# A mask by a select of GpSimd, expert shares by broadcast DMA, and early weight fetches

## The edit

The order of the 128 positions in a block becomes that of memory (token, then head), so that the causal mask inside a diagonal block is a plain triangle. TensorE no longer adds a mask product to each diagonal block; GpSimd overwrites the masked probabilities of the phase's two diagonal blocks with zero before it subtracts. The routing weights are no longer split into three bfloat16 parts and spread over 64 partitions by a product with `sel`: they are turned in float32, in two steps for 8 tiles, stored to DRAM, and read back by DMAs that broadcast one row to 64 partitions, into a ring of four. In the last stage the weights of the first eight tiles are fetched between the scatters, one after every fourth.

```diff
 def score_piece(p, slot, ph, j):
-                    ins = pe.matmul(out, k2[0:KAUG, slot, key, :], q2[0:KAUG, slot, t, :], start=False, stop=key < t,
+                    ins = pe.matmul(out, k2[0:KAUG, slot, key, :], q2[0:KAUG, slot, t, :], start=False, stop=True,
                                     skip_group_check=True)
-                    if key == t:
-                        ins = pe.matmul(out, identb, mask_kq, start=False, stop=True, skip_group_check=True)
...
 def pack(dst, slot, lo, half):
-                return dst[lo:lo + HD, slot, :, half * 64:half * 64 + 64].rearrange("p t (h x) -> p t h x", x=TT)
+                return dst[lo:lo + HD, slot].rearrange("p t (x i) -> p t i x", x=TT)[:, :, half * 8:half * 8 + 8, :]
...
 def low_part(p, ph):
                 pool.wait_ge(probs, 3 * p + 5)
+                big = PHASES[ph][0]
+                ends = prob[:, ph % PBUFS, :].rearrange("p (n c) -> p n c", c=P)[:, big:PT + 1:PT - big, :]
+                pool.affine_select(ends, ends, [[0, 2], [1, P]], ALU.is_ge, 0.0, 0, -1).then_inc(masked, 1)
+                pool.wait_ge(masked, p + 1)
                 pool.tensor_tensor(prob_l[:, ph % PBUFS, :], prob[:, ph % PBUFS, :], prob_h[:, ph % PBUFS, :],
                                    ALU.subtract).then_inc(low_probs, 1)
...
 # projection stage
-            def turn_parts(c):
-                pe.wait_ge(parts_ready, c + 1)
-                for k in range(RC):
-                    out = psR[0:PARTS * NE, :].bitcast(BF16)[:, k * P:(k + 1) * P]
-                    ins = pe.transpose(out, parts[:, c * RC + k].rearrange("p a b -> p (a b)"), identb)
-                ins.then_inc(parts_turned, 1)
+            def turn_shares(h):
+                if h % 2 == 0:
+                    pe.wait_ge(share_ready, h // 2 + 1)
+                else:
+                    pe.wait_ge(cw_ready, h)
+                for k in range(RC // 2):
+                    ins = pe.transpose(psR[0:NE, k * P:(k + 1) * P], v[:, h * RC // 2 + k, :], ident[:])
+                ins.then_inc(shares_turned, 1)
...
-                split_parts(step, dve, [parts[:, k, j, :] for j in range(PARTS)], v[:, k], t[:, k])
...
+                sp.dma_start(cw_d[:, c * RC * P:(c + 1) * RC * P], cw[:, c * RC * P:(c + 1) * RC * P]).then_inc(cw_stored[c], 16)
...
 # first expert stage: the sync engine, then TensorE and VectorE
+            for i in range(NP_ * BLOCKS):
+                r, c = i // NP_, i % NP_
+                if c == 0 and r % 2 == 0:
+                    sp.wait_ge(cw_stored[r // 2], 16)
+                if i >= SHARES:
+                    j = i - SHARES
+                    sp.wait_ge(hid_ready, j // NP_ * NC + j % NP_ + 1)
+                for e in range(2):
+                    sp.dma_start(share[64 * e:64 * e + 64, i % SHARES, :],
+                                 cw_d[2 * c + e:2 * c + e + 1, tokens(r)].broadcast_to([64, TB])).then_inc(share_loaded[i % SHARES], 16)
+                if i == NP_:
+                    sp.dma_start(wide(xs_d), wide(blank_rows)).then_inc(blanked, 16)
...
-                if c < NP_:
-                    ins = pe.matmul(psC[:, n % 2, :], sel[:, c, :], cwT[:, tokens(r)], start=True, stop=True)
...
+                    i = n // NC * NP_ + c
+                    dve.wait_ge(share_loaded[i % SHARES], 32 * (i // SHARES + 1))
                     dve.wait_ge(prod_ready, n + 1)
-                    dve.tensor_tensor(hid[:, n % 2, :], prod[:], psC[:, n % 2, :], ALU.mult).then_inc(hid_ready, 1)
+                    dve.tensor_tensor(hid[:, n % 2, :], prod[:], share[:, i % SHARES, :], ALU.mult).then_inc(hid_ready, 1)
...
 # last stage, sorting: GpSimd
                 for k in range(TILES):
                     pool.indirect_dma_start(xs_d[:], bass.IndirectOffsetOnAxis(ap=slot[:, k:k + 1], axis=0), rows[:, k, :],
                                             None).then_inc(sorted_, 16)
+                    if k == 3:
+                        pool.wait_ge(hot_ready, 4)
+                    if k % 4 == 3:
+                        j = k // 4
+                        pool.indirect_dma_start(w[:, j, :], None, w_rows[:], bass.IndirectOffsetOnAxis(ap=w_row[:, j:j + 1], axis=0)
+                                                ).then_inc(w_loaded[j], 16)
...
 # last stage, experts: GpSimd
-            for j in range(TR):
-                fetch(j)
```

More of the change, by code:

```diff
@@ L34 @@
 PAIRS = HEADS // 2
-PARTS = 3
 MPARTS = 2
@@ L242, in _, with attention_block @@
             evict(NG - 1)
-def attention_block(nc, xh, xl, wq, wk, wv, identb, causal, mask_kq, row_mask, vd, od, aug, x, bias, o, o_loaded):
+def attention_block(nc, xh, xl, wq, wk, wv, identb, causal, row_mask, vd, od, aug, x, bias, o, o_loaded):
     with ExitStack() as ctx:
@@ L272, in attention_block @@
         split_high, split_low = sem("split_high"), sem("split_low")
+        masked = sem("masked")
         score_ps, probs, low_probs, pv_done = sem("score_ps"), sem("probs"), sem("low_probs"), sem("pv_done")
@@ L658, in turn_v @@
                     for t in range(PT):
-                        src = vd[tile * P + h * GROUP_TOK + t * TT:tile * P + h * GROUP_TOK + (t + 1) * TT, :].rearrange("x (i d) -> i x d", i=HEADS)
+                        src = vd[tile * P + h * GROUP_TOK + t * TT:tile * P + h * GROUP_TOK + (t + 1) * TT, :].rearrange("x (i d) -> x i d", i=HEADS)
                         sp.dma_start(vp[:, slot + h, t, 0:2 * HD], src).then_inc(v_loaded[slot // 2], 16)
@@ L664, in store_outs @@
                 for idx in range(4 * n, 4 * n + 4):
-                    dst = od[g * GROUP_TOK + ORDER[idx] * TT:g * GROUP_TOK + (ORDER[idx] + 1) * TT, :].rearrange("x (i d) -> i x d", i=HEADS)
+                    dst = od[g * GROUP_TOK + ORDER[idx] * TT:g * GROUP_TOK + (ORDER[idx] + 1) * TT, :].rearrange("x (i d) -> x i d", i=HEADS)
                     sp.dma_start(dst, outs[:, s % 2, idx, :]).then_inc(o_stored[s % 2][n], 16)
@@ L733, with projection_block @@
 RC = 8
-def projection_block(nc, x, xT, wp, od, ident, identb, half, norm_sems, o_first, o_loaded, loads, cwT, wgate, gbias, lower4):
+def projection_block(nc, x, xT, wp, od, ident, identb, half, norm_sems, o_first, o_loaded, loads, cw, cw_d, cw_stored, wgate, gbias, lower4):
     NE, TOPK, SCALE = 16, 4, 2.5
@@ L754, in projection_block @@
         den = sb("den", [P, TILES])
-        parts = sb("parts", [P, TILES, PARTS, NE], BF16)
         psT, psY, psX, psR = pst("psT", [P, 2, KC * P]), pst("psY", [P, 2, 512]), pst("psX", [P, 512]), pst("psR", [P, 512])
@@ L758, in projection_block @@
         weights_loaded, logits, scored, steps, ranked = sem("weights_loaded"), sem("logits"), sem("scored"), sem("steps"), sem("ranked")
-        parts_ready, parts_turned, cw_ready = sem("parts_ready"), sem("parts_turned"), sem("cw_ready")
+        share_ready, shares_turned, cw_ready = sem("share_ready"), sem("shares_turned"), sem("cw_ready")
         measured, gathered, var_ready, rstd_ready, stat_ready, norm_ready, norm_turned, evicted = norm_sems
@@ L778, in _ @@
             sp.wait_ge(weights_loaded, 16 * len(loads))
+            for c in range(CHUNKS):
+                sp.wait_ge(cw_ready, 2 * c + 2)
+                sp.dma_start(cw_d[:, c * RC * P:(c + 1) * RC * P], cw[:, c * RC * P:(c + 1) * RC * P]).then_inc(cw_stored[c], 16)
         @block.tensor
@@ L810, in route @@
                 if c:
-                    pe.wait_ge(cw_ready, c)
+                    pe.wait_ge(cw_ready, 2 * c)
                 else:
@@ L834, in _ @@
                 if n % 8 == 5 and n >= 21 and (n - 21) // 8 < CHUNKS - 1:
-                    turn_parts((n - 21) // 8)
+                    turn_shares((n - 21) // 8 * 2)
+                if n % 8 == 6 and n >= 22 and (n - 22) // 8 < CHUNKS - 1:
+                    turn_shares((n - 22) // 8 * 2 + 1)
                 if n % 8 == 7 and 15 <= n < 47:
                     route((n - 15) // 8)
-            turn_parts(CHUNKS - 1)
+            for h in (2 * CHUNKS - 2, 2 * CHUNKS - 1):
+                turn_shares(h)
         @block.scalar
@@ L863, in sigmoids, with take_shares @@
                 act.activation(scores[:, chunk(c), :], psR[:, 0:RC * NE].rearrange("p (t e) -> p t e", e=NE), ACT.Sigmoid).then_inc(scored, 1)
-            def take_parts(c):
-                act.wait_ge(parts_turned, c + 1)
-                act.activation(cwT[:, c * RC * P:(c + 1) * RC * P], psR[0:PARTS * NE, :].bitcast(BF16), ACT.Copy).then_inc(cw_ready, 1)
+            def take_shares(h):
+                act.wait_ge(shares_turned, h + 1)
+                act.activation(cw[:, h * 512:(h + 1) * 512], psR[0:NE, :], ACT.Copy).then_inc(cw_ready, 1)
             for n in range(TILES + 15):
@@ L875, in _ @@
                     evict(n // 4 - 2)
+                if n % 8 == 6 and n >= 22 and (n - 22) // 8 < CHUNKS - 1:
+                    take_shares((n - 22) // 8 * 2)
                 if n % 8 == 7 and n >= 23 and (n - 23) // 8 < CHUNKS - 1:
-                    take_parts((n - 23) // 8)
```

(54 more changed lines are left out.)

## The computation

```python
# first: causal attention, 16 heads of 64, scores over 1024 positions of a group
#   (64 tokens x 16 heads, read in the order of memory)
wei = jnp.where(causal, q @ k * hs ** -0.5, -jnp.inf); out = softmax(wei) @ v; x += out @ proj
# second: 16 experts of width 64, four of them chosen for a token, and a shared one of width 128
cw = one_hot(topk_idx) * topk_w                       # tokens x 16 routing weights
y = einsum('nei,ne,ehi->nh', silu(hg) * hu, cw, Wd);  y += silu(x @ Ws_g.T) * (x @ Ws_u.T) @ Ws_d.T
# third: a selective scan (untouched)
# fourth: 8 experts of width 512, one for each token
expert_id = argmax(x @ wr + br); out = (gelu(x @ w1[e] + b1[e]) @ w2[e] + b2[e])  # e = expert_id
```

## Baseline

| what | before |
|---|---|
| time, median of 3 runs | 2112.19 us (2111.78 to 2114.9) |
| time of the profiled execution | 2114.67 us |
| its span | 2112.8 us |
| TensorE busy | 1741.5 us (82%) |
| VectorE busy | 1526.7 us (72%) |
| ScalarE busy | 1204.2 us (57%) |
| GpSimd busy | 1198.0 us (57%) |

### Profiler output for the unedited kernel

The page is one execution under the profiler, slowest core; times in us unless marked ns, Lnnn a source line. Parts: engine busy times, 40 slices in busy tenths (PEclk is TensorE's granted clock), DMA queues, the critical chain, the costliest instruction groups (busy, mean ns, idle before and its releaser), DMA issues. The chain is left out here.

```text
span 2112.8 us, 52053 instructions
## 1 busy us (share of the span) xinstructions
PE 1741.5 (82%) x20313; PEld 1225.0 (58%) x20313; DVE 1526.7 (72%) x3499; ACT 1204.2 (57%) x2286; POOL 1198.0 (57%) x802
## 2 busy tenths in 40 slices
PE   3899999999999999998968999883666656668383
PEld 2688888888888888887963333331222222226383
DVE  5788888888888888884464555576999999985121
ACT  5577777777777777774532222355555455543151
POOL 4366666666766666663100000005999999972674
PEclk9899999999999999999978999996999999996597
DMA  2122222222222222225611000003444444420485
GB/s 89 45 58 61 58 61 61 52 61 60 58 62 58 61 60 60 53 61 160 204 41 49 1 0 0 0 10 112 157 156 148 154 156 162 146 85 10 150 267 182
DMA packets 208547, 181.16 MB, mean 86 GB/s; under 512 B 157832, under 2 KB 176080, under 8 KB 208256
## 3 DMA queue, kind: packets, MB, share of 16 engines
q1 hardware_dynamic: 196192, 150.54, 24.1%
q0 software_dynamic: 7888, 25.20, 3.6%
q10 hardware_dynamic: 4224, 2.10, 0.3%
HBM read 136.38 MB, written 43.95 MB: 85 GB/s over the span
## 5 line engine op out<-in xcount | busy, mean ns | idle before, releaser
L692 POOL TENSOR_TENSOR at_prob_l<-at_prob 128x1152 bf16<-128x1152 f32 x257 | 541.6, 2107 | 142.9 <-ACT at_prob L487 137.9
L487 ACT ACTIVATE at_prob<-at_psS 128x384 f32<-128x384 f32 x774 | 378.7, 489 | 200.7 <-PE at_psS L343 125.2
L1429 PE MATMUL ms_psY<-ms_part_y,ident 128*128 128x512 f32 x512 | 259.6, 633 | 163.2 <-DVE ms_part_y L1514 122.4
L343 PE MATMUL at_psS<-at_q,at_k 80*128 80x128 bf16 x2322 | 362.5, 220 | 0.0
L342 PE MATMUL at_psS<-at_q,at_k 128*128 128x128 bf16 x2322 | 360.5, 219 | 0.6 <-ACT at_prob L487 0.6
L565 DVE CUSTOM_DVE_ANT_0 at_seen<-at_psM,w_causal 128x384 bf16<-128x384 f32 (+3 forms) x530 | 275.9, 521 | 72.5 <-PE at_psM L354 65.5
L1474 POOL TENSOR_TENSOR ms_inject<-ms_du,ms_b_all 128x1024 f32<-128x1024 f32 x128 | 300.7, 2349 | 19.1 <-DVE xT L1507 12.1
L1445 ACT ACTIVATE ms_decay<-delta,mb_aneg 128x512 f32<-128x512 f32 x256 | 177.0, 692 | 202.5 <-DVE xT L1507 199.9
L372 PE MATMUL at_psO<-at_vp,at_prob 128*128 128x65 bf16 x2304 | 288.3, 193 | 0.0
L374 PE MATMUL at_psO<-at_vp,at_prob_l 128*128 128x65 bf16 x2304 | 288.1, 194 | 0.0
L373 PE MATMUL at_psO<-at_vp,at_prob 128*128 128x64 bf16 x2304 | 286.0, 191 | 0.0
(11 more groups left out here) (257 smaller groups left out, 3814.8 us busy)
## 6 DMA issues: line engine op xcount, KB each, us to landing
ms_b_all<-bc_rows SPq DMA_DIRECT2D x64, 512.0 KB, 4.9
ms_c_all<-bc_rows SPq DMA_DIRECT2D x64, 512.0 KB, 3.7
v_by_token<-at_vs SPq DMA_DIRECT2D x33, 512.0 KB, 2.9
at_vp<-v_by_token SPq DMA_DIRECT2D x528, 32.0 KB, 2.2
heads_out<-at_outs SPq DMA_DIRECT2D x512, 32.0 KB, 1.9
pr_o<-heads_out SPq DMA_DIRECT2D x28, 512.0 KB, 3.4
sorted_in<-in_blank_rows SPq DMA_DIRECT2D x1, 2515.5 KB, 10.3
m_xin<-sorted_in SPq DMA_DIRECT2D x9, 258.0 KB, 4.7
```

The source lines that it names most:

```text
L343: ins = pe.matmul(out, k2[0:KAUG, slot, key, :], q2[0:KAUG, slot, t, :], start=False, stop=key < t, skip_group_check=True)
L487: act.activation(prob[:, ph % PBUFS, j * 384:(j + 1) * 384], psS[:, (3 * ph + j) % 2, 0:384], ACT.Exp, scale=HD ** -0.5).then_inc(probs, 1)
L692: pool.tensor_tensor(prob_l[:, ph % PBUFS, :], prob[:, ph % PBUFS, :], prob_h[:, ph % PBUFS, :], ALU.subtract).then_inc(low_probs, 1)
L1429: ins = pe.matmul(psY[:, c, half], ident[:], part_y[:, v % 3, half], start=False, stop=n == NS - 1)
```

## Forecast, written ahead of the run

The prediction took TensorE to bound attention and the first expert stage, and GpSimd the last stage. Its terms summed as 2112 - 30 - 29 + 6 = 2059, rounded to 2060 us, range 2046 to 2090.

## Timing with the edit

Change in run time: +40.9%.

| what | before | after |
|---|---|---|
| time, median of 4 runs | 2113.55 us (2111.78 to 2115.47) | 2977.58 us (2976.28 to 2978.31) |
| ratio to before | | 1.4087, 95% interval 1.4063 to 1.4112 |
| span of the profiled execution | 2112.8 us | 2973.7 us |

What follows compares the result with a forecast made beforehand.

Steps and rivals of the forecast that it cites:

- the strided packing should cost ScalarE and VectorE nothing: Attention: packing queries and keys in the new order was claimed to add no time on either engine.
- The mask product and the select: Attention: dropping 516 mask products saves about 30 us; GpSimd's selects, 0.4 to 0.67 us each, fit its idle time.
- The way to a slower kernel that was named: Attention: select takes 1.3 us or more, GpSimd becomes the bound, time about 2150 us; chance of slower 0.08.
- The first expert stage: First expert stage: without the weight product 0.52 us saved for each of 64, 33 us, less 4 us.
- Turning them in two steps: Routing weights: the two-step turning was claimed to cost what the dropped splitting gives.
- The last stage: Last stage: eight fetches moved to the scatters cost 10 us there, about 4 us come back, 6 us lost.

## Afterwards

### Why the prediction was wrong

Forecast were 2060 us, with 2046 to 2090 as the range, and 2977.6 us came. The main cause: the new order of the positions makes the packing of queries and keys write single 2-byte elements 32 bytes apart. On ScalarE such an instruction takes 2.34 us instead of 0.59 us. ScalarE makes the exponentials too, and TensorE waited for them. The order alone, put into the kernel before, made it 2999.1 us; the changed kernel with the same data in the same places, but written in runs of eight neighbours, took 2061.4 us.

- **The step that failed: "the strided packing should cost ScalarE and VectorE nothing".** It was asserted, with no row behind it, since no instruction of the kernel before wrote 2-byte elements far apart. ScalarE has 540 of these instructions in attention, about 1.75 us longer each, 945 us in all; neighbours overlap in the trace, and ScalarE's busy time over the whole span grew by 906 us (1204.2 to 2110.3). Before, it was busy 688 of the 907 us of attention. So it became the bound (1555 of 1760 us busy), the exponentials stood behind the packings, TensorE waited 461 us for them, and its granted clock over attention fell from 0.99 to 0.74. Attention ended 883 us later, and that is more than the whole loss. That there is such a price could be read beforehand: the Trainium skill, in "SBUF — State Buffer", section "Specifications (TRN2)", tells of SBUF in pieces of 16 bytes, with a penalty for each access that crosses to a new one. The trace agrees in kind: every element of the new packing lies in a new piece, and in runs of 16 bytes the packing takes 588 ns.
- **The mask product and the select: right, once the packing is out of the way.** 516 products at 0.06 us were to give 30 us, and a select of 0.4 to 0.67 us was to fit into GpSimd's idle time. The select took 406 ns. With the packing written in runs of eight, the stretch from the first to the last value product became 28.4 us shorter than before (865.4 against 893.8 us), and GpSimd was busy 721 of 900 us of attention. In the changed kernel itself dropping the mask products was worth little: attention ended at 1871.2 us, and with the order alone, mask products kept, at 1875.2 us.
- **The way to a slower kernel that was named was the wrong one.** A select of 1.3 us or more was to make GpSimd the bound of attention. The select was not the danger: GpSimd idled 866 us ahead of it in the changed kernel.
- **The first expert stage: right.** 33 us less 4 us for stalls was the forecast; the stage became 31.0 us shorter, so about half of the 4 us were lost. With the small product gone most up products follow each other at 2.57 or 2.58 us, the same distance as the shared expert had before (2.57 us), so silu and the multiplications fitted in. The routing weights, fetched by DMA about four steps ahead, landed 2.9 us after their issue (median), and the trace shows no wait of VectorE for them. Turning them in two steps was to cost what the dropped splitting gave: from the first projection product to the first multiplication of the expert stage it was 133.7 us, and 134.5 us in the kernel that still split them and had only the new order.
- **The last stage: right in its sign, somewhat too small.** 6 us were to be lost, 9.1 us were. Eight indirect DMAs moved ahead of a barrier cost 11.2 us there, not 10, and gave back only 2.1 us in the loop, not 4: from the first input load to the first fetch that waits for a tile it is 8.7 us, where 6 were allowed for, since the input's load, a product at about half speed (2.05 us for the first eight instructions, 1.06 us for later ones) and the gelu come first. These two parts alone, with the old attention, gave 2089.8 us against 2113.5 us.

That the kernel with runs of eight lands at 2061 us, beside the forecast, says that the other terms were sized about right, with some luck, since their errors offset each other in part: up to the first projection product 4.7 us more were won than forecast and in the first experts 2 us more, and in the last stage 3 us more were lost. It doesn't save the prediction: the sentence on the packing, left unpriced, was worth 916 us (2977.6 less 2061.4), some 17 times the 53 us of the sum.

### What to carry to other kernels

Ask of every changed access pattern which dimension it walks innermost, and how many bytes lie between two elements written one after the other; if no row of the profile has such a write, the term has no price, and that belongs in the range. Where a layout must be interleaved, keep the destination's neighbours innermost and put the large step on the source, above all if the source is PSUM: another order of the same elements in the packing was worth 916 us here (2977.6 against 2061.4 us). And work moved ahead of a barrier on the engine that is the bound on both sides of it is paid in full there and won back only as far as the engine wasn't going to wait anyway.

### What the runs showed of the hardware

Plain copies of 64 x 512 elements, mean duration of one over six, one engine at work at a time, one execution (writes from float32 in SBUF; the other side is in order):

| form | ScalarE | VectorE | GpSimd |
|---|---|---|---|
| bfloat16 written in order | 629 ns | 419 ns | 606 ns |
| step of 4 bytes | 770 ns | 445 ns | 744 ns |
| step of 8 bytes | 1336 ns | 726 ns | 1311 ns |
| step of 16 bytes | 2462 ns | 1292 ns | 2442 ns |
| step of 32 bytes | 2342 ns | 1230 ns | 2311 ns |
| runs of 4 bytes, 32 bytes apart | 662 ns | 420 ns | 637 ns |
| runs of 8 or 16 bytes, 32 bytes apart | 629 ns | 419 ns | 607 ns |
| float32 written 32 bytes apart | 1117 ns | 618 ns | 1092 ns |
| bfloat16 read 32 bytes apart from SBUF | 1117 ns | 609 ns | 1087 ns |
| float32 read 256 bytes apart from PSUM | 591 ns | 682 ns | not run |

- The price of a lone bfloat16 write grows with the step up to 16 bytes and stays there: from 16 to 32 bytes it doesn't rise. That fits the pieces of 16 bytes of the Trainium skill, "Advanced Engine Details and Errata", section "Memory Cachelines".
- The same section of the Trainium skill promises full performance if accesses that follow each other hit the same piece, and wants at least two hits in it. Here the measurement decides: a step of 8 bytes has two hits in each and takes 1336 ns against 629 ns, while a pair of neighbours in every second piece takes 662 ns. What counts in these rows is that neighbours are written one after the other.
- A lone 2-byte write costs twice a lone 4-byte write at the same distance (2342 and 1117 ns on ScalarE). Why wasn't tried.
- Reading and writing far apart at once costs ScalarE no more than the writing alone: 2366 ns for the packed copy in attention, 2342 ns for the copy with only the writes apart.
- The step of 256 bytes in PSUM costs these copies nothing: 591 ns in order and 591 ns apart on ScalarE, 682 and 682 ns on VectorE.
